# Blocked weight layout, gamma sums on ScalarE, and split weight quantisation in a linear-attention plus ternary-FFN kernel

## The diff under test

Host code lays the weights out in blocks, so that each tile of Wog, Wig, W1, W2 and W3 is contiguous. The gamma sums go in 136 jobs of up to 128x2048, on ScalarE (Abs with an accumulated sum), all issued ahead of the 16 chunks; their loads begin after the last piece of the prefix. In the FFN the quantisation and the matmuls of W1 and W2 have checkpoints of their own, and each sigmoid and product waits for its own half.

```diff
@@ gamma @@
-                    w = min(GT, fdim - off)
-                    gjobs.append((m, r[:, a, off:off + w], w))
+                    w = min(2048, fdim - off)
+                    gjobs.append((m, srcd[a, :, off:off + w], w))
...
-                        sy.wait_ge(ve.h, ck[f"g_red{n - 2}"])
+                        sy.wait_ge(sc.h, ck[f"g_red{n - 2}"])
+                    else:
+                        sy.wait_ge(pe.h, ck[f"pe_pre_state{NPC - 1}"])
...
-                    ve.inc(v.tensor_reduce(col, buf, AX.X, ALU.add, apply_absolute_value=True))
+                    s.wait_ge(sc.h, sc.v)
+                    sc.inc(s.activation(junk_b[:, 0:w], buf, AF.Abs, accum_out=col))
...
-        emit_gamma(48)
+        emit_gamma(10 ** 9)
...
-                emit_gamma(3 if gseq % 2 == 0 else 4)
-                gseq += 1
...
-        emit_gamma(NGALL)
@@ weights of the projection; W1, W2 and W3 likewise @@
-                    d_wog.rearrange("(a p) o -> p a o", p=128)[:, :, os_i * OS:(os_i + 1) * OS]))
+                ws.dma(gp.dma_start(wb.rearrange("p a t -> p (a t)"), d_wog[os_i, :, :]))
@@ FFN tile @@
-                    sy.wait_ge(ve.h, ck[f"ve_q12_{ft - 2}"])
+                    sy.wait_ge(ve.h, ck[f"ve_q2_{ft - 2}"])
...
+                if ft >= 2:
+                    v.wait_ge(pe.h, ck[f"pe_x1_{ft - 2}_1"])
+                quant(v, wr1, wq1_sb, 0)
+                ck[f"ve_q1_{ft}"] = ve.v
...
+            def ph8_pe_x1(te, ft=ft):
+                te.wait_ge(ve.h, ck[f"ve_q1_{ft}"])
+                for half in range(2):
...
+                        li = te.matmul(bank(bkid)[:, 0:512], wq1_sb[:, hh, :],
+                                       y1T[:, hh, half * 512:(half + 1) * 512],
+                                       start=(hh == 0), stop=(hh == HT - 1))
+                    pe.inc(li)
+                    ck[f"pe_x1_{ft}_{half}"] = pe.v
...
+                quant(v, wr2, wq2_sb, 1)
+                ck[f"ve_q2_{ft}"] = ve.v
...
+            def ph8_pe_x2(te, ft=ft):
+                te.wait_ge(ve.h, ck[f"ve_q2_{ft}"])
...
-                s.wait_ge(pe.h, ck[f"pe_x12_{ft}"])
+                s.wait_ge(pe.h, ck[f"pe_x1_{ft}_0"])
...
+                v.wait_ge(sc.h, ck[f"sc_sgf{ft}_0"])
+                v.wait_ge(pe.h, ck[f"pe_x2_{ft}_0"])
                 ve.inc(v.tensor_mul(h_sb[:, ft, 0:512], sgf0, bank(bks[2])[:, 0:512]))
+                v.wait_ge(sc.h, ck[f"sc_sgf{ft}_1"])
+                v.wait_ge(pe.h, ck[f"pe_x2_{ft}_1"])
                 ve.inc(v.tensor_mul(h_sb[:, ft, 512:1024], sgf1, bank(bks[3])[:, 0:512]))
```

More of the change, by code:

```diff
@@ L59, in _build @@
     d_wk = nc.dram_tensor("wkT", [H, KD], F32, kind="ExternalInput").ap()
[L60 to L64, removed]
+    d_wog = nc.dram_tensor("wogB", [NOS, 128, HT * OS], F32, kind="ExternalInput").ap()
+    d_wig = nc.dram_tensor("wigB", [NOS, 128, HT * OS], F32, kind="ExternalInput").ap()
+    d_w1 = nc.dram_tensor("w1B", [FT, 128, HT * 128], F32, kind="ExternalInput").ap()
+    d_w2 = nc.dram_tensor("w2B", [FT, 128, HT * 128], F32, kind="ExternalInput").ap()
+    d_w3 = nc.dram_tensor("w3B", [DT, 128, FT * 128], F32, kind="ExternalInput").ap()
     d_gw = nc.dram_tensor("g_w", [H], F32, kind="ExternalInput").ap()
@@ L151, in _build @@
         kfac = rf[:, 7680:8192]
-        gam0 = rf[:, 8192:9216]
-        gam1 = rf[:, 9216:10240]
+        gam0 = rf[:, 6144:8192]
+        gam1 = rf[:, 8192:10240]
         stats = rf[:, 10240:10752]
@@ L226, in _build @@
         for m, srcd in enumerate((d_w1, d_w2, d_w3)):
-            r = srcd.rearrange("(a p) f -> p a f", p=128)
-            fdim = r.shape[2]
-            na = r.shape[1]
+            nb, _, fdim = srcd.shape
             c0 = len(gjobs)
-            for a in range(na):
+            for a in range(nb):
                 off = 0
                 while off < fdim:
-                    w = min(GT, fdim - off)
-                    gjobs.append((m, r[:, a, off:off + w], w))
+                    w = min(2048, fdim - off)
+                    gjobs.append((m, srcd[a, :, off:off + w], w))
                     off += w
@@ L238, in _build @@
         NGALL = len(gjobs)
-        assert NGALL <= 288
+        assert NGALL <= 288, NGALL
         gamma_n = [0]
@@ L258, in emit_gamma, with gred @@
                 blk.sync(gdma)
-                def gred(v, n=n, buf=buf, col=col, w=w, gsem=gsem):
-                    v.wait_ge(gsem.h, ck[f"g_ld{n}"])
-                    ve.inc(v.tensor_reduce(col, buf, AX.X, ALU.add, apply_absolute_value=True))
-                    ck[f"g_red{n}"] = ve.v
-                blk.vector(gred)
+                def gred(s, n=n, buf=buf, col=col, w=w, gsem=gsem):
+                    s.wait_ge(gsem.h, ck[f"g_ld{n}"])
+                    if n == 0:
+                        s.wait_ge(pe.h, ck[f"pe_pre_state{NPC - 1}"])
+                    s.wait_ge(sc.h, sc.v)
+                    sc.inc(s.activation(junk_b[:, 0:w], buf, AF.Abs, accum_out=col))
+                    ck[f"g_red{n}"] = sc.v
+                blk.scalar(gred)
                 gamma_n[0] += 1
@@ L690, in ph6_gp @@
                     gp.wait_ge(pe.h, ck[f"pe_go{os_i - 2}_{TT - 1}"])
-                ws.dma(gp.dma_start(
-                    wb[:, :, :],
-                    d_wog.rearrange("(a p) o -> p a o", p=128)[:, :, os_i * OS:(os_i + 1) * OS]))
-                ws.dma(gp.dma_start(
-                    gb[:, :, :],
-                    d_wig.rearrange("(a p) o -> p a o", p=128)[:, :, os_i * OS:(os_i + 1) * OS]))
+                ws.dma(gp.dma_start(wb.rearrange("p a t -> p (a t)"), d_wog[os_i, :, :]))
+                ws.dma(gp.dma_start(gb.rearrange("p a t -> p (a t)"), d_wig[os_i, :, :]))
                 ck[f"gp_wog{os_i}"] = (ws.h, ws.v)
@@ L837, in gfin_pe @@
         def gfin_pe(te):
-            te.wait_ge(ve.h, ck[f"g_red{NGALL - 1}"])
+            te.wait_ge(sc.h, ck[f"g_red{NGALL - 1}"])
             te.wait_ge(sc.h, ck[f"sc_sg{NOS - 1}_{TT - 1}"])
@@ L926, in _build @@
         ck["ve_y1T_done"] = ve.v
+        p8_lastuse = {}
         for ft in range(FT):
@@ L935, in ph8_sy, with quant, ph8_ve_q1 @@
                 else:
-                    sy.wait_ge(ve.h, ck[f"ve_q12_{ft - 2}"])
[L937 to L942, removed]
+                    sy.wait_ge(ve.h, ck[f"ve_q2_{ft - 2}"])
+                wsem.dma(sy.dma_start(wr1.rearrange("p a t -> p (a t)"), d_w1[ft, :, :]))
+                wsem.dma(sy.dma_start(wr2.rearrange("p a t -> p (a t)"), d_w2[ft, :, :]))
                 ck[f"sy_w12_{ft}"] = (wsem.h, wsem.v)
             blk.sync(ph8_sy)
-            def ph8_ve_q(v, ft=ft, wr1=wr1, wr2=wr2):
-                wq1_sb, wq2_sb = (wq1A, wq2A) if ft % 2 == 0 else (wq1B, wq2B)
+            def quant(v, wraw, wqd, m):
+                srcf = wraw.rearrange("p a t -> p (a t)")
+                dst = wqd.rearrange("p a t -> p (a t)")
+                v.wait_ge(ve.h, ve.v)
+                ve.inc(v.tensor_single_scalar(dst, srcf, nth_c[:, m:m + 1], ALU.is_le))
+                ve.inc(v.tensor_single_scalar(pq8, srcf, th_c[:, m:m + 1], ALU.is_ge))
+                v.wait_ge(ve.h, ve.v)
+                ve.inc(v.tensor_sub(dst, pq8, dst))
+            def ph8_ve_q1(v, ft=ft, wr1=wr1):
+                wq1_sb = wq1A if ft % 2 == 0 else wq1B
                 wsh, wsv = ck[f"sy_w12_{ft}"]
@@ L983, in ph8_pe @@
+                quant(v, wr1, wq1_sb, 0)
+                ck[f"ve_q1_{ft}"] = ve.v
+            blk.vector(ph8_ve_q1)
+            def ph8_pe_x1(te, ft=ft):
+                wq1_sb = wq1A if ft % 2 == 0 else wq1B
+                te.wait_ge(ve.h, ck[f"ve_q1_{ft}"])
                 for half in range(2):
+                    bkid = (4 * ft + half) % 7
+                    prev = p8_lastuse.get(bkid)
+                    if prev is not None:
+                        te.wait_ge(prev[0], prev[1])
                     for hh in range(HT):
-                        te.matmul(bank(bks[half])[:, 0:512], wq1_sb[:, hh, :],
-                                  y1T[:, hh, half * 512:(half + 1) * 512],
-                                  start=(hh == 0), stop=(hh == HT - 1))
@@ L988, in ph8_pe @@
-                for half in range(2):
-                    for hh in range(HT):
-                        li = te.matmul(bank(bks[2 + half])[:, 0:512], wq2_sb[:, hh, :],
+                        li = te.matmul(bank(bkid)[:, 0:512], wq1_sb[:, hh, :],
                                        y1T[:, hh, half * 512:(half + 1) * 512],
                                        start=(hh == 0), stop=(hh == HT - 1))
-                pe.inc(li)
-                ck[f"pe_x12_{ft}"] = pe.v
-            blk.tensor(ph8_pe)
@@ L998, in ph8_sc, with ph8_ve_q2 @@
-            def ph8_sc(s, ft=ft):
-                s.wait_ge(pe.h, ck[f"pe_x12_{ft}"])
+                    pe.inc(li)
+                    ck[f"pe_x1_{ft}_{half}"] = pe.v
+            blk.tensor(ph8_pe_x1)
+            def ph8_ve_q2(v, ft=ft, wr2=wr2):
+                wq2_sb = wq2A if ft % 2 == 0 else wq2B
```

(70 more changed lines are left out.)

## The computation

```python
# x: (2, 4096, 2048); Wq, Wk: (128, 2048); Wog, Wig: (2048, 2048)
# w1, w2: (5632, 2048); w3: (2048, 5632)
q, k_sig = silu(x @ Wq.T) * SCALE, sigmoid(x @ Wk.T)
gf = log_sigmoid(-k_sig)
# S = exp(g_t)[:, None] * S + k_t[:, None] * v_t[None, :];  o_t = q_t @ S
o = _gla(q, k_sig, x, gf)
go = o @ Wog.T + x @ Wig.T
rms = o * rsqrt(mean(o * o) + EPS) * g_weight
x = layernorm(x + rms * go * sigmoid(go))

def _quantize(w):
    gamma = mean(abs(w))
    return clip(round(w / (gamma + EPS)), -1.0, 1.0)
x1 = x @ _quantize(w1).T
x2 = x @ _quantize(w2).T
out = layernorm(x + (sigmoid(x1) * x2) @ _quantize(w3).T)
```

## Baseline

| what | value |
|---|---|
| time before, median of 2 (3372.45 to 3428.09) | 3400.27 us |
| the profiled execution's own time, its span | 3303.84 us, 3302.3 us |
| cores, shortest to longest span | 3260.3 to 3302.3 us |
| PE, DVE, ACT busy | 48%, 35%, 11% of the span |
| chain that ended last, by engine | PE 38%, DVE 26%, DMA 23%, ACT 5% |
| chain: first gamma load that the kernel waits for | at 282.94 us |
| chain: first residual load, behind the projection | at 1296.15 us |
| chain: first FFN matmuls | at 1401.94 us |

### Its profile

How to read it: one execution, slowest core, us unless ns; L and a number is a source line. 1 busy time by engine, 2 the same in 40 slices (tenths; PEclk the granted TensorE clock), 3 DMA queues, 4 the chain that set the end, 5 groups by cost and what they waited for, 6 DMA issues and landing times.

```text
span 3302.3 us, 19140 instructions; the slowest of 8 cores (3260.3 to 3302.3 us)
## 1 busy us (share of the span) xinstructions
PE 1569.8 (48%) x7110; PEld 744.4 (23%) x7110; DVE 1166.4 (35%) x1463; ACT 368.1 (11%) x435; POOL 49.2 (1%) x66
## 2 busy tenths in 40 slices
PE   0430275633333330255555555555555557676650
PEld 0110012523222330122222222222222223222220
DVE  0224445444444455433222333333322242333324
ACT  0330000111111112100000000000000000000010
POOL 1000000000000000000000000000000000000000
PEclk9765555766666775587777777777777778778775
DMA  9994404777777666222223222222222223242302
GB/s 159 147 140 141 142 13 55 180 182 184 180 179 194 178 180 185 52 76 76 77 76 77 77 77 76 72 67 66 76 77 76 61 75 100 70 105 71 86 26 95
DMA packets 372780, 348.91 MB, mean 106 GB/s; under 512 B 11600, under 2 KB 326992, under 8 KB 371664
## 3 DMA queue, kind: packets, MB, share of 16 engines
q1 hardware_dynamic: 314848, 285.29, 31.1%
q0 software_dynamic: 57840, 62.39, 12.5%
HBM read 389.07 MB, written 8.39 MB: 120 GB/s over the span
## 4 chain that ended last, share of the span: by engine, by line
PE 38%; DVE 26%; DMA 23%; ACT 5%; issue 4%; another core or an unknown queue 2%; DVEq 0%; SPq 0%; ACTq 0%; POOL 0%; POOLq 0%
PE ps L985 12%; PE ps L990 9%; DMA rf<-w2T 7%; DMA rf<-w3T 7%; DMA rf<-w1T 6%; PE ps L1067 5%; DVE rf L262 5%; PE ps L1069 5%; DVE rb L962 3%; DVE rb L965 3%; DVE rb L963 3%; DMA rh<-x_preT 2%; DVE rb L1052 2%; ACT L1003 2%
## 5 line engine op out<-in xcount | busy, mean ns | idle before, releaser
L985 PE MATMUL ps<-rh,rb 128*128 128x512 bf16 x1408 | 403.1, 457 | 552.4 <-DVE rb L965 552.4
L262 DVE TENSOR_REDUCE rf<-rf 128x1 f32<-128x1024 f32 (+1 forms) x280 | 323.9, 1158 | 446.5 <-DMA rf<-w2T 152.3
L1067 PE MATMUL ps<-rbig,rb 128*128 128x512 bf16 x704 | 289.8, 412 | 114.7 <-DVE rb L1055 114.7
L985 PEld LDWEIGHTS ps<-rh,rb 128*128 128x128 bf16 x1408 | 156.4, 113 | 798.8 <-issue 696.1
L1012 DVE TENSOR_TENSOR rbig<-rf,ps 128x512 bf16<-128x512 f32 x44 | 30.3, 688 | 847.8 <-ACT rf L1004 847.8
L990 PE MATMUL ps<-rh,rb 128*128 128x512 bf16 x1408 | 311.1, 379 | 0.0
L1069 PE MATMUL ps<-rbig,rb 128*128 128x512 bf16 x704 | 288.0, 409 | 0.0
L714 PE MATMUL ps<-rbig 128*128 128x256 bf16 x512 | 128.1, 295 | 190.9 <-ACT rf L730 190.9
L714 PE MATMUL ps<-rh,rbig 128*128 128x256 bf16 x512 | 126.5, 293 | 172.5 <-ACT rf L730 171.1
L1003 ACT ACT_TABLE_LOAD x44 | 56.5, 1283 | 1194.8 <-PE ps L990 1194.8
L990 PEld LDWEIGHTS ps<-rh,rb 128*128 128x128 bf16 x1408 | 137.9, 98 | 166.0
(11 more groups left out here) (167 smaller groups left out, 1304.9 us busy)
## 6 DMA issues: line engine op xcount, KB each, us to landing
rf<-w3T SPq DMA_DIRECT2D x88, 512.0 KB, 4.6
rf<-w1T SPq DMA_DIRECT2D x44, 1024.0 KB, 6.0
rf<-w2T SPq DMA_DIRECT2D x44, 1024.0 KB, 9.5
rf<-w3T SPq DMA_DIRECT2D x16, 2816.0 KB, 12.4
rf<-w1T SPq DMA_DIRECT2D x80, 512.0 KB, 4.4
rf<-w2T SPq DMA_DIRECT2D x80, 512.0 KB, 4.3
rf<-x_seg POOLq DMA_DIRECT2D x8, 1024.0 KB, 5.7
y_out<-rf SPq DMA_DIRECT2D x16, 512.0 KB, 2.6
```

Source lines behind the costliest of these rows:

```text
L262: ve.inc(v.tensor_reduce(col, buf, AX.X, ALU.add, apply_absolute_value=True))
L985: te.matmul(bank(bks[half])[:, 0:512], wq1_sb[:, hh, :], y1T[:, hh, half * 512:(half + 1) * 512], start=(hh == 0), stop=(hh == HT - 1))
L1067: te.matmul(b0[:, 0:512], wq3[:, ftl, :], h_sb[:, ftl, 0:512], start=(ftl == 0), stop=(ftl == FT - 1))
```

## A guess before measuring

The prediction took a serial FFN loop and the gamma sums ahead of the projection as the bounds. Span 3302 - 290 - 95 = 2917 us, with timed runs 98 us above, gave about 3010 us, range 2900 to 3120 us.

## Measured

Faster: a run takes 15.6% less time than it did.

| kernel | median us | ratio to before, 95% interval | profiled span us |
|---|---|---|---|
| before, in this comparison | 3298.54 (10 runs) | 1 | 3302.3 |
| after | 2798.03 (11 runs) | 0.8443 [0.8402, 0.8484] | 2764.9 |

The changed kernel takes 15.6% less time. Ratios leave disturbed runs out, so they aren't exactly ratios of medians. The kernel before took 3298.54 us in this comparison, not the 3400.27 us of its first two runs.

A forecast was written before the change was run, and what follows sets the result against it.

The forecast's parts named there:

- 290 us for the FFN: Quantised FFN, 44 tiles: saving 6.6 us a tile from a period of 28.28 us, 290 us in all.
- 95 us for the stretch ahead of it: Gamma sums, attention and projection ahead of the FFN: ending at about 1200 us instead of 1296 us, some 95 us saved.
- the FFN loop loses W2's quantisation and the sigmoids: FFN tile: TensorE starts after W1 alone, with W2's quantisation (3.82 us) and the sigmoids under the matmuls.
- The size of that term: FFN tile: 16.0 us matmuls, about 1.2 us to last product's end, 3.9 us W1, 0.6 us start: 21.7 us.
- the clock did help, as the prediction allowed outside its sum: FFN matmuls: a shorter pause might keep TensorE's clock up and win up to 2 us a tile more.
- What the move of the sums is worth: Gamma sums on ScalarE: 136 jobs at 4.8 us, 650 us, ending near 950 us; attention hides under them, projection follows.
- The squares: Work after the sums, beside the projection's tiles, ahead of the FFN: about 20 us.
- The 58 tiles: Projection tiles left to run after the gamma sums: some 58, at an estimated 3.8 us each.
- blocked weights cost or bring nothing: Weight loads: blocks cost nothing on the path, as those loads were already mostly hidden.
- The route to slower: ScalarE's new order: 10 us jobs from shared bandwidth, sums ending at 1640 us, time near 3700 us; slower given 0.02.
- The base: Whole kernel: predicted span 2917 us, plus 98 us by which timed runs stood above the profiled execution.

## Looking back

### Why the prediction was right in direction and too high

**Main cause of the outcome.** The FFN's tile was a serial loop, and the change takes one of its two quantisations (W2's), both sigmoids and one product off it: 28.28 us a tile become 20.48 us, 344 us over 44 tiles. Separate checkpoints for W1 and W2 in the FFN, put alone into the kernel before, made it 0.8942 of the time [0.8905, 0.898]; the full change makes it 0.8443 [0.8402, 0.8484]. The second cause, about a third of the gain, is the stretch ahead of the FFN, where the sums of |w| are gathered: with only the FFN's tile put back to one checkpoint, the changed kernel took 0.9467 of the time before [0.9416, 0.9519]. Without the larger jobs there is nothing of that third: with 128x1024 in place of 128x2048 the stretch took 1498 us, longer than the 1402 us of the kernel before. With the larger jobs on VectorE, ahead of attention, it took 1336 us, and on ScalarE 1207 us; so in this order 129 of the 195 us hang on the engine as well.

The prediction failed in the size of both its terms, each put too small: 290 us for the FFN, which gave 344 us, and 95 us for the stretch ahead of it, which gave 195 us.

**That the FFN loop loses W2's quantisation and the sigmoids: right.** The chain after shows just what was forecast: matmuls, one product, W1's quantisation.

**The size of that term: too small.** The prediction gave the new tile 21.7 us; it takes 20.48 us, so the 290 us were 344 us. The pause was put at 1.2 + 3.9 + 0.6 us and is 4.96 us: 0.44 us of issue that stood ahead of the second product, behind the first, is gone, and the start after the pause costs 0.25 us, not 0.6. The matmuls' 16.0 us became 15.5 us: before, the first 32 took 10.02, 9.07 and 8.59 us in turn, with pauses of 12.3 us ahead of them; after a pause of 5.0 us they take 8.60 us each time. Over all 44 tiles they took 9.16 us before and 8.60 us after (403.1 and 378.6 us), with the granted clock at 0.78 and 0.91. So the clock did help, as the prediction allowed outside its sum, but by 0.6 us a tile where it named up to 2 us.

**What the move of the sums is worth: the mechanism half right, 95 us for 195 us.** Half the sum of landing and work on ScalarE, as two buffers allow, was the right form ((5.1 to 5.8 + 3.33) / 2 is 4.2 to 4.6 us, and a job took 4.51 us); attention hid under the sums and the projection came behind them, as forecast. The sums were put at 650 us and their end near 950 us. They took 613 us (4.51 us a job instead of 4.8 us) and ended at 873 us. Of these 77 us, 37 are the shorter jobs and 23 the start: the first job began at 260 us and not at 283 us, where the chain before had first waited for a load and from where 650 us lead to 933 us. The other 17 us the prediction had added without a row. The squares took 20.5 us, as forecast. The 58 tiles ran at 3.55 us instead of 3.8 us, some 15 us in all, with the granted clock at 1.00 over 190 us of nearly unbroken matmuls. In the kernel before it was 0.67 over the projection (600 to 1290 us).

The Trainium skill, page "TensorE: Matmul & The Clock Gate", section "What's actually happening", says that the half-rate clock is the default and that activity releases it. The trace agrees: 0.50 (1.2 GHz) in the 380 us without a matmul, 1.00 (2.4 GHz) in the projection that followed.

**What carries it: not asked in the prediction.** It treated the larger jobs, the engine and the order as one move. The runs part them. With jobs of half the size the sums took 902 us in place of 613 us. With VectorE instead of ScalarE the stretch ahead of the FFN was 129 us longer, as attention waited for it. The order, all sums ahead, is a loss: with 24 jobs ahead of attention and the rest among the projection's tiles the kernel took 0.8142 of the time before [0.8106, 0.8178], against 0.8443. There the projection runs under the loads of the sums, and the FFN began at 1127.8 us in place of 1207.3 us. The prediction saw that the projection would wait for the sums and priced the wait within a gain; it didn't see that the wait could be left out.

**That blocked weights cost or bring nothing: right.** With the row layout back for all five matrices the ratio was 0.8421 [0.8394, 0.8449], the same as with blocks.

**The route to slower: wrong in its size.** It needed jobs of 10 us. They took 4.51 us, with the loads at 229 to 243 GB/s.

**The base.** The time was counted from 3400 us, a median of two runs, 98 us above the profiled execution. Of the other eight executions of the kernel before, six took 3288.7 to 3299.0 us; the median of all ten is 3298.54 us, and the kernel after lies 33 us above its span. Of the 212 us between forecast and result some 150 us are span (54 in the FFN, 100 ahead of it, W3's part 1 us the other way) and the rest is that offset. Without the 98 us the forecast would have been 2917 us, still 119 us too high, so the two terms and not the base carry the miss.

Not tried: jobs of 128x2048 on VectorE in the old order. What ScalarE is worth in that order, and so whether the move to it was needed at all, is open.

### What to carry to other kernels

In a loop where one engine prepares for another in program order, write out the chain of one period and ask which links the consumer's first instruction needs; a checkpoint after the first half of the preparation was worth two thirds of this gain. A two-buffer stream of loads is paid per job: double the job before moving it to another engine, and keep work that doesn't need its result under it rather than behind it. Packet counts and layouts that look bad weren't worth changing here, where the chain didn't wait for them.

### What the runs showed of the hardware that was not expected

Each of the 136 gamma jobs paid a table load of 1.28 us on ScalarE, although the same activation (Abs) had run just before: 174.5 us in all, and 349.0 us with 272 jobs. Eight squares that the code issues in one function, L640, had a single load ahead of them, and the two activations behind them in that function, Ln and Exp, had none. In this kernel every function of the code that issues activations began with a load, whether or not the activation had changed; inside a function a further one came only ahead of some changes (x6 at L414, ahead of a Ln behind two Sigmoids). Not tried: several gamma jobs in one function, which by these rows would take up to 1.28 us off a job's 3.33 us on ScalarE, an estimate.

```profile
872.78 0.19 ACT L265 ACTIVATION_READ_ACCUMULATOR rh<-rf 128x1 f32 x1
873.04 1.28 ACT L640 ACT_TABLE_LOAD   x1
874.34 1.91 ACT L640 ACTIVATE rh<-rb 128x2048 bf16<-128x2048 bf16 x1
876.15 0.19 ACT L640 ACTIVATION_READ_ACCUMULATOR rh<-rb 128x1 f32 x1
876.43 1.91 ACT L640 ACTIVATE rh<-rb 128x2048 bf16<-128x2048 bf16 x1
```

Above is the timeline of the kernel after: start us, duration us, engine, line, operation. The first line ends the last gamma job, the next the first square's load; the second square has none.

The clock was granted in full, 1.00, for 190 us of the projection, on every one of the eight cores while TensorE was busy for 187.7 to 190.0 us on each. The slowest core:

```profile
900.00:1090.00 190.00, 188.67 (x1729) 168.89 (x1728) 50.95 (x112) 92.71 (x112) 7.42 (x14) 1.00 0.44 79
```
